# The last 96 gate and up rows of a mixture-of-experts layer, repacked into one full weight tile and one tile of high and low weights

### What does this kernel compute?

```
C, S, D = 16, 256, 256          # N = 4096 tokens
F, E, K, CAP_FACTOR = 352, 16, 2, 1.25
def _mlp(h, wg, wu, wd):
    return jax.nn.silu(h @ wg) * (h @ wu) @ wd
cap = int(np.ceil(CAP_FACTOR * N * K / E))     # 640 rows of an expert
expert_outputs = jax.vmap(_mlp)(expert_inputs, w_gate, w_up, w_down)
return x + _mlp(x, sw_gate, sw_up, sw_down) + output_tokens
```

### What was edited?

The third tile (f = 2) is computed differently. Its 96 gate rows are 32 + 64 and its 96 up rows the same. The last 64 gate rows and the last 64 up rows stand beside each other in one full tile: 6 matmuls into the gate bank, gate in partitions 0 to 63 and up in 64 to 127. The other 32 gate and 32 up rows, high and low weights beside each other (4 x 32 = 128), make the tile into the up bank: 2 matmuls by high x of all 128 columns and 2 by low x of the high 64. That is 10 matmuls where there were 12. The low half of this bank (partitions 64 to 127) is copied to SBUF by ACT, added to the high half by DVE, then ACT takes silu of the 32 gate rows, and DVE does two multiplications, one of 64 rows and one of 32. The weight split of a gate and up matrix becomes three pieces instead of one on each of ACT and DVE, and the last down rows are loaded by two DMAs in the swapped order. The shared weights are split in the attention stage in five pieces where there were three.

```diff
@@ -964,8 +964,8 @@
                         if at["sums"] == (c, i - 1):
                             act.wait_ge(router.sums_ps, k + 1)
                             router.copy_places(sums_bank())
-                    for k in {(C - 1, 7): (0,), (C, 1): (1, 2)}.get((c, i), ()):
-                        act.wait_ge(sw_loaded, 64)
+                    for k in {(C - 1, 7): (0, 1, 2), (C, 1): (3, 4)}.get((c, i), ()):
+                        act.wait_ge(sw_loaded, 80)
                         whole, high, low = shared_w.pieces(0, *shared_w.shared())[k]
                         A_(high, whole, ACT.Copy).then_inc(sw_high, 1)
                     if (c, i) == (C + 1, 3):
@@ -1154,16 +1154,17 @@
                         if at["gates"] == (c, i):
                             router.gates(dve, link, k)
                     if (c, i) == (C, 0):
-                        shared_low(0)
+                        for k in range(shared_w.GU):
+                            shared_low(k)
                     if (c, i) == (C + 1, 1):
-                        shared_low(1)
+                        shared_low(3)
                     if (c, i) == (C + 1, 4):
                         last_y()
                         high, low_ = shared_w.first_x()
                         dve.wait_ge(first_hi, 1)
                         TT(low_, y_t[:, :, 0:low_.shape[2]], high.bitcast(F32), ALU.subtract)
                         dve.wait_ge(router.list_ps, router.LISTED)
-                        shared_low(2)
+                        shared_low(4)
 
         @block.tensor
         def _(pe):
@@ -1643,6 +1644,7 @@
         E, D, F = self.w_gate.shape
         self.E, self.DT, self.FT, self.F, self.D = E, D // P, -(-F // P), F, D
         self.rest = F - (self.FT - 1) * P
+        self.tail = P // 2
         self.gu_cols = self.DT * 2 * F
         self.cols = self.gu_cols + self.FT * D
         self.raw = sb("raw", [P, 2, self.cols])
@@ -1655,7 +1657,10 @@
     def region(self, k):
 
         at, mid = 2 * self.cols * k, 2 * self.cols * k + 2 * self.gu_cols
-        return (self.split[:, at:mid].rearrange("p (l t g f) -> p l t g f", l=2, t=self.DT, g=2),
+        cut = at + 4 * self.DT * (self.F - self.rest + self.tail)
+        gu = (self.split[:, at:cut].rearrange("p (l t n) -> p l t n", l=2, t=self.DT),
+              self.split[:, cut:mid].rearrange("p (t n) -> p t n", t=self.DT))
+        return (gu,
                 self.split[:, mid:at + 2 * self.cols].rearrange("p (l t d) -> p l t d", l=2, t=self.FT))
 
     def region_flat(self, k):
@@ -1681,13 +1686,26 @@
         for k, w in ((0, wg), (1, wu)):
             sp.dma_start(gu[:, :, k], w.rearrange("(t p) f -> p t f", p=P)).then_inc(done, 16)
         sp.dma_start(dn[:, 0:self.FT - 1], wd[0:full].rearrange("(t p) d -> p t d", p=P)).then_inc(done, 16)
-        sp.dma_start(dn[0:self.rest, self.FT - 1], wd[full:]).then_inc(done, 16)
+        cut = self.F - self.tail
+        sp.dma_start(dn[0:self.tail, self.FT - 1], wd[cut:]).then_inc(done, 16)
+        sp.dma_start(dn[self.tail:self.rest, self.FT - 1], wd[full:cut]).then_inc(done, 16)
+
+    GU = 3
 
     def pieces(self, b, gu, dn):
+
 
         rgu, rdn = self.views(b)
         r, f = self.rest, self.FT - 1
-        return [(rgu, gu[:, 0], gu[:, 1]), (rdn[:, 0:f], dn[:, 0, 0:f], dn[:, 1, 0:f]),
+        whole, last = self.F - self.rest, self.F - self.tail
+        (main, narrow), n = gu, 2 * (self.rest - self.tail)
+        return [
+            (rgu[:, :, :, 0:whole],) + tuple(main[:, l, :, 0:2 * whole].rearrange("p t (g f) -> p t g f", g=2)
+                                             for l in range(2)),
+            (rgu[:, :, :, last:],) + tuple(main[:, l, :, 2 * whole:].rearrange("p t (g f) -> p t g f", g=2)
+                                           for l in range(2)),
+            (rgu[:, :, :, whole:last],) + tuple(narrow[:, :, n * l:n * (l + 1)].rearrange("p t (g f) -> p t g f", g=2)
+                                                for l in range(2)), (rdn[:, 0:f], dn[:, 0, 0:f], dn[:, 1, 0:f]),
                 (rdn[0:r, f], dn[0:r, 0, f], dn[0:r, 1, f])]
 
 
@@ -1733,10 +1751,13 @@
     R = [(t + 1) // 2 for t in NT]
     NX = [XB if is_expert(i) else int(i > 0) for i in range(NU)]
 
+    H, FULL = weights.tail, F - weights.rest
+    SUMS = [sum(j % FT == FT - 1 for j in range(k)) for k in K]
+
     def before(counts):
         return [sum(counts[:i]) for i in range(NU + 1)]
 
-    GU, DN, XN = before(K), before(R), before(NX)
+    TS, GU, DN, XN = before(SUMS), before(K), before(R), before(NX)
     XP = before([XB if is_expert(i) else 0 for i in range(NU)])
     TURN = {3: (0, 1), 5: (2,)}
     LAST = unit_of(E - 1)
@@ -1761,6 +1782,7 @@
         x_ps, x_hi, x_lo = sem("x_ps"), sem("x_hi"), sem("x_lo")
         gu_ps, sg_ready, hf_ready = sem("gu_ps"), sem("sg_ready"), sem("hf_ready")
         hh_ready, hl_ready = sem("hh_ready"), sem("hl_ready")
+        tail_low, tail_sums = sem("tail_low"), sem("tail_sums")
         d_ps, yb_ready, h_done = sem("d_ps"), sem("yb_ready"), sem("h_done")
         gw_hi, gw_lo, dw_hi, dw_lo = sem("gw_hi"), sem("gw_lo"), sem("dw_hi"), sem("dw_lo")
         w_in, g_in, sent = [[sem(f"{s}{b}") for b in range(2)] for s in ("w_in", "g_in", "sent")]
@@ -1821,13 +1843,25 @@
                     f = j % FT
                     q = GU[i] + j
                     need(pe, hf_ready, q - 1)
-                    for g, bank in ((0, GB), (1, UB)):
-                        m = 0
+                    main, narrow = gu
+                    gate, up = psum[GB + q % 2], psum[UB + q % 2]
+                    parts = [(dt, l, r) for dt in range(DT) for l, r in PARTS]
+                    x = [x_view(i, r)[:, :, c0:c0 + cw] for r in range(2)]
+                    if f < FT - 1:
+                        for g, bank in ((0, gate), (1, up)):
+                            for m, (dt, l, r) in enumerate(parts):
+                                at = FULL * g + f * P
+                                last = mm(bank[:, 0:cw], main[:, l, dt, at:at + P], x[r][:, dt], start=(m == 0),
+                                          stop=(m == len(parts) - 1))
+                    else:
+                        for m, (dt, l, r) in enumerate(parts):
+                            mm(gate[:, 0:cw], main[:, l, dt, 2 * FULL:], x[r][:, dt], start=(m == 0),
+                               stop=(m == len(parts) - 1))
+                        mm(up[:, 0:cw], narrow[:, 0], x[0][:, 0], start=True, stop=False)
                         for dt in range(DT):
-                            for l, r in PARTS:
-                                last = mm(psum[bank + q % 2][0:FW[f], 0:cw], gu[:, l, dt, g, f * P:f * P + FW[f]],
-                                          x_view(i, r)[:, dt, c0:c0 + cw], start=(m == 0), stop=(m == 3 * DT - 1))
-                                m += 1
+                            mm(up[0:H, 0:cw], narrow[:, dt, 0:H], x[1][:, dt], start=False, stop=False)
+                        for dt in range(1, DT):
+                            last = mm(up[:, 0:cw], narrow[:, dt], x[0][:, dt], start=False, stop=(dt == DT - 1))
                     last.then_inc(gu_ps, 1)
                     if is_expert(i) and is_expert(i + 1):
                         for k in TURN.get(j, ()):
@@ -1903,18 +1937,19 @@
 
             def gate_up_high(n):
                 i = unit_of(n)
-                act.wait_ge(w_in[n % 2], 64 * (n // 2 + 1))
+                act.wait_ge(w_in[n % 2], 80 * (n // 2 + 1))
                 if n == 0:
                     act.wait_ge(router.list_ps, T // router.QT)
                 if n >= 2:
                     act.wait_ge(gu_ps, GU[i - 1])
-                whole, high, _ = weights.pieces((n + 1) % 2, *weights.expert(n))[0]
-                A_(high, whole, ACT.Copy).then_inc(gw_hi, 1)
+                for whole, high, _ in weights.pieces((n + 1) % 2, *weights.expert(n))[:weights.GU]:
+                    last = A_(high, whole, ACT.Copy)
+                last.then_inc(gw_hi, 1)
 
             def down_high(n):
                 if n >= 2:
                     act.wait_ge(d_ps, DN[unit_of(n) - 1])
-                for whole, high, _ in weights.pieces((n + 1) % 2, *weights.expert(n))[1:]:
+                for whole, high, _ in weights.pieces((n + 1) % 2, *weights.expert(n))[weights.GU:]:
                     A_(high, whole, ACT.Copy).then_inc(dw_hi, 1)
 
             def rows_out(i):
@@ -1948,7 +1983,15 @@
                             x_high(i + 1, 1)
                         act.wait_ge(gu_ps, q + 1)
                         need(act, hf_ready, q - 1)
-                        A_(sg[0:FW[f], q % 2, 0:cw], psum[GB + q % 2][0:FW[f], 0:cw], ACT.Silu).then_inc(sg_ready, 1)
+                        rows = P if f < FT - 1 else H
+                        if f == FT - 1:
+                            A_(sg[H:, q % 2, 0:cw], psum[UB + q % 2][H:, 0:cw], ACT.Copy).then_inc(tail_low, 1)
```

(26 more changed lines are left out.)

### What does the profiler show before the change?

One profiled execution on the slowest core, in us unless ns is written; L12 is line 12 of the kernel. 1 busy time (PEld: TensorE's weight loads), 2 busy tenths in 40 slices (PEclk: granted clock), 3 DMA queues, 4 the chain that ended last, 5 costly groups with the idle time before them and its releaser, 6 DMA issues. The chain is left out here.

```text
span 895.8 us, 19608 instructions
## 1 busy us (share of the span) xinstructions
PE 809.3 (90%) x7206; PEld 696.6 (78%) x7206; DVE 616.2 (69%) x1352; ACT 485.2 (54%) x1080; POOL 506.4 (57%) x650
## 2 busy tenths in 40 slices
PE   4265699999999999999898898999999999999998
PEld 3265577777777677777565778999999999999887
DVE  6999356688888989988754686665565565464276
ACT  5555222677676666666554233565665665665432
POOL 1999223425544547764456754367777777773700
PEclk9676798899999999999887699999999999999999
DMA  9333488676866565555302302266777667662582
GB/s 307 106 67 73 105 127 93 108 107 99 148 102 96 84 93 85 86 85 86 51 15 72 110 1 61 85 133 156 126 138 169 122 129 182 120 126 31 59 282 95
DMA packets 107527, 96.72 MB, mean 108 GB/s; under 512 B 30024, under 2 KB 104616, under 8 KB 107432
## 3 DMA queue, kind: packets, MB, share of 16 engines
q1 hardware_dynamic: 90584, 73.66, 39.2%
q0 software_dynamic: 15360, 21.15, 14.8%
q10 hardware_dynamic: 1488, 0.66, 0.4%
HBM read 40.99 MB, written 28.65 MB: 78 GB/s over the span
## 5 line engine op out<-in xcount | busy, mean ns | idle before, releaser
L1828 PE MATMUL bank<-xt,split 128*128 128x320 f32 (+4 forms) x1440 | 239.3, 324 | 3.8 <-DVE xt L1977 1.7
L1828 PEld LDWEIGHTS bank<-xt,split 128*128 128x128 f32 (+1 forms) x1440 | 217.6, 181 | 15.8 <-issue 4.8
L1025 DVE TENSOR_REDUCE mx<-bank 128x2 f32<-128x512 f32 x256 | 164.7, 686 | 44.3 <-PE bank L1210 43.8
L955 ACT ACTIVATE pr<-bank 128x512 f32<-128x512 f32 x256 | 139.7, 598 | 43.1 <-PE bank L1214 42.0
L2059 DVE TENSOR_TENSOR hf<-bank,sg 128x320 f32<-128x320 f32 (+5 forms) x123 | 63.6, 517 | 140.2 <-ACT sg L1951 138.2
L2115 POOL DMA_INDIRECT sum_scratch<-yb,sum_row x75 | 119.4, 1592 | 49.9 <-ACT yb L1930 31.9
L1951 ACT ACTIVATE sg<-bank 128x320 f32<-128x320 f32 (+5 forms) x123 | 56.7, 461 | 125.4 <-PE bank L1828 122.4
L1859 PE MATMUL bank<-split,hid 128*128 128x256 f32 (+1 forms) x1008 | 124.5, 283 | 0.0
L1859 PEld LDWEIGHTS bank<-split,hid 128*128 128x128 f32 (+1 forms) x1008 | 121.2, 189 | 0.5
L2106 POOL DMA_INDIRECT xg<-y_scratch,sum_row x80 | 86.2, 1077 | 54.7 <-issue 19.8
L1210 PE MATMUL bank<-split 48*128 48x256 f32 x512 | 101.2, 312 | 10.4 <-DVE mx L1025 6.0
(11 more groups left out here) (227 smaller groups left out, 1365.0 us busy)
## 6 DMA issues: line engine op xcount, KB each, us to landing
split<-raw SPq DMA_DIRECT2D x189, 128.0 KB, 4.8
raw<-in_L_ffn_w_gate_dram SPq DMA_DIRECT2D x16, 352.0 KB, 3.6
raw<-in_L_ffn_w_up_dram SPq DMA_DIRECT2D x16, 352.0 KB, 4.2
sum_scratch<-zero SPq DMA_DIRECT2D x1, 4736.0 KB, 17.6
y_scratch<-y SPq DMA_DIRECT2D x16, 256.0 KB, 3.0
raw<-in_L_ffn_w_down_dram SPq DMA_DIRECT2D x16, 256.0 KB, 4.8
h_scratch<-h_out SPq DMA_DIRECT2D x30, 128.0 KB, 2.7
out_dram<-h_tok SPq DMA_DIRECT2D x7, 512.0 KB, 4.1
```

The lines of the kernel that those rows point to most:

```text
L955: A_(pr[:, 2 * (i % 4) + k].rearrange("p t s -> p (t s)"), psum[S2B + k], ACT.Exp, scale=SCALE).then_inc(p_ready, 1)
L1025: nc.vector.tensor_reduce(mx[:, :, 2 * j + k], psum[S1B + k].rearrange("p (t s) -> p t s", t=QT), AX.X, ALU.max).then_inc(s1_max, 1)
L1828: last = mm(psum[bank + q % 2][0:FW[f], 0:cw], gu[:, l, dt, g, f * P:f * P + FW[f]], x_view(i, r)[:, dt, c0:c0 + cw], start=(m == 0), stop ...
```

### How long did it take before?

| | before |
|---|---|
| median of 3 runs | 893.38 us |
| profiled execution, its own time | 897.56 us |
| span of the profiled execution | 895.8 us |
| PE busy | 809.3 us (90%), 7206 matmuls |
| PE weight loads (PEld) busy | 696.6 us (78%) |
| DVE busy | 616.2 us (69%) |
| ACT busy | 485.2 us (54%) |
| L1828, gate and up matmuls | 1440, 239.3 us busy |
| L1859, down matmuls | 1008, 124.5 us busy |
| L2059, DVE hf = up bank x sg | 123, 63.6 us busy |
| L1951, ACT silu | 123, 56.7 us busy |

### What happened to the run time?

Change in run time: +2.9%.

The kernel after takes 919.69 us (median of 4 runs, 916.22 to 921.0), the kernel before 893.46 us in the same comparison. The ratio is 1.0291 (95% interval 1.0254 to 1.0329), so the change costs 26 us. The forecast had the side right and the size wrong: it said 903 us, range 893 to 911.

What follows compares the result with a forecast made beforehand. Where the experts run, TensorE was taken to bound the kernel. 14 us lost in 16 experts, less 3.9 us kept in the shared units: 893.4 + 14 - 4 = 903.5 us, predicted as 903 us, range 893 to 911.

Steps and rivals of the forecast that it cites:

- the side: Whole kernel: slower, given a chance of 0.80, against 0.13 for faster and 0.07 for same.
- The main cause: Third tile's path to hf becomes copy, add, silu, two multiplications across ACT and DVE; PE waits about 1.5 us per expert.
- The worth of the removed matmuls: Experts save 10.3 us, shared units 3.4 and some 0.5 us; with nothing else the gain would be 14 us.
- The wait in an expert: Before the fifth tile PE waits about 1.5 us once in each expert; net some 0.9 us lost in each.
- a path 1.8 us longer: Third tile, experts: add 0.49, second silu 0.44, second multiplication 0.49, weight split in three pieces an estimated 0.4 us.
- 0.57 us of slack: Before the change, third tile's hf was ready at 701.71 and PE came to the fifth tile at 702.28.
- PE there 0.3 us earlier: At an expert's fifth tile PE arrives 0.3 us earlier, which was counted into its wait of about 1.5 us.
- The shared units: The down product follows the third tile and hides the longer path, so their 3.9 us stay gained.
- All experts were taken to be alike: Each of the 16 experts was charged the same net loss of some 0.9 us, 14 us in all.
- The sum: Whole kernel: 893.4 us, plus 14 lost in the experts, less 4 gained in the shared units, is 903.5 us.
- 9.62 us of work in a window of 19.40 us: Expert window: PE busy in all 19.40 us, DVE 9.62 and ACT 11.48 us, so removed matmuls and new PE waits count.

### Why the prediction had the side right and the size wrong

**The main cause, which the forecast named.** The third tile of every chunk got a longer path from matmul to released bank: a copy on ScalarE (ACT), an add on VectorE (DVE), a second silu, a second multiplication. TensorE (PE), which was busy without a gap in the steady experts, now waits in each of them, mostly for this tile, and that costs more than the removed matmuls give. Put alone on the old kernel, with its 12 matmuls in every third tile, this path took the time from about 895 to 919.57 us; with the copy, the add and the waits between the engines alone taken from the new kernel it took 894.24 us instead of 919.69.

**The worth of the removed matmuls** was forecast as 14 us if nothing else changed. Right: leaving two matmuls out of each third tile of the old kernel, and nothing else, gave 881.19 us, 14 us less. (An expert gave 0.60 us, not the 0.64 of the forecast.)

**The wait in an expert** was forecast at 1.5 us, from a path 1.8 us longer, 0.57 us of slack and PE there 0.3 us earlier; net 0.9 us lost. The net is right: in the experts between the first and the last two, the time from one to the next (the period) grew from 16.99 to 17.96 us. But it is right with two sizes off that cancel, which is luck. The path from the end of the first tile to hf of the third grew by 1.54 us and not by 1.8: for the weight split in three pieces 0.4 us had been put in, and between the second tile's multiplication and what follows the split the trace shows 0.14 us more (711.51 - 709.43 = 2.08 against 700.58 - 698.64 = 1.94 us). So PE waits for 1.3 us at the fifth tile, counted from PE's starts. And it waits for another 0.2 us at the sixth, for the fourth tile's multiplication, which the forecast did not name.

All four removed matmuls were credited to an expert, and PE's earlier arrival at the fifth tile charged as more waiting. That comes to what the trace shows: the path leaves PE at the end of the first tile and returns at the fifth, so the two matmuls removed in between win nothing, and only those of the second chunk count. With the same small instructions on both, packed tiles of 10 matmuls and old tiles of 12 differed by 0.30 us in a period.

**The shared units** were forecast to keep their gain of 3.9 us, because there the down product follows the third tile and hides the longer path. This step failed, and it is the largest part of the miss. The first block with its 4 shared units, up to the transposes of the first expert, took 2.7 us longer, and the last five 2.8 us: 5.5 us lost instead of 3.9 us won. The down product does hide a path of some 4 us, but DVE comes to it late. In the last block it adds the gathered rows to the result (L2059) in the same queue, and the first of these waits for its DMA ahead of the third tile's add. The timeline of the kernel after there (start us, us, engine, line, op; in brackets idle time before it and what ended it):

```profile
876.87 0.69 DVE L2059 TENSOR_TENSOR h_tok<-h_tok,raw 128x512 f32<-128x512 f32 x1 [3.27 <-DMA raw<-sum_scratch]
877.59 0.68 DVE L2103 TENSOR_TENSOR sg<-bank,sg 64x512 f32<-64x512 f32 x1
878.30 0.63 ACT L1993 ACTIVATE sg<-sg 32x512 f32<-32x512 f32 x1 [4.54 <-DVE sg L2103]
878.96 0.69 DVE L2111 TENSOR_TENSOR hf<-bank,sg 64x512 f32<-64x512 f32 x1 [0.69 <-ACT sg L1993]
879.67 0.68 DVE L2112 TENSOR_TENSOR hf<-sg 32x512 f32<-32x512 f32 x1
...
880.41 3.02 PE L1854 MATMUL bank<-xt,split 128*128 128x512 f32 x12 [0.88 <-DVE hf L2112]
...
884.85 1.65 PE L1858 MATMUL bank<-xt,split 128*128 128x512 f32 x6 [1.42 <-DVE hf L2108]
```

The old kernel had that DMA wait too (3.29 us), but behind it came one multiplication and not four dependent steps of 0.63 to 0.69 us, and PE did not wait. The first block lost in a like way, at one wait for hf that the old kernel did not have:

```profile
526.22 2.60 PE L1858 MATMUL bank<-xt,split 128*128 128x512 f32 x6 [2.22 <-DVE hf L2108]
```

Behind this wait the granted clock was 0.57 for 3 us, and the ten matmuls of this tile took 530.20 - 526.22 = 3.98 us where those of the next shared unit take 544.73 - 542.35 = 2.38: 1.6 us more. What each of the two blocks lost is read from one trace of each kernel.

**All experts were taken to be alike.** The first and the last were not. Behind the first expert's tiles stands the down product of a shared unit of only two row tiles (18 matmuls, 2.38 us, instead of 45 and 5.5 us); it is too short to hide the second chunk's path, and PE waited 2.03 us for the next x, where it had waited 0.25 us: with the fifth tile's wait 2.75 us more up to the second expert. In the last expert no transposes stand ahead of the fifth tile, PE waited 1.91 us, and then the granted clock fell. The stretch from the last expert but one, with its own wait, up to the next shared unit grew by 4.2 us. Three experts at 0.9 us each had been in the sum, and they took 7.0 us.

**The sum.** Over the forecast there are 9.4 us from the shared units, 4.3 us from these three experts and 0.9 us from the 13 others, less 1.8 us by which the part ahead of the layer ran shorter in the profiled execution: 12.8 us. The forecast's terms before rounding, 16 times 0.9 less 3.9, are 10.5 us, and the span grew by 23.3. The range's upper end of 911 us allowed for none of the two large terms.

**The deeper reading that was missed.** The forecast argued from VectorE's (DVE's) 9.62 us of work in a window of 19.40 us, as if that left it free. The window is longer than an expert, which took 16.99 us, and in the nine microseconds that serve the tiles DVE was busy for 8.31 of 9.26 us before the change. In such a stretch added work cost in both places that were tried. A copy and an add of like length put behind the release of the banks, where nothing waits for them, still cost 11.5 us (894.24 to 905.74 us), and the real ones, ahead of it, 14 us more. The three-piece weight split with a second silu and a second multiplication, on the old tiles, cost 0.8% (901.6 against 894.61 us). And with the new kernel's low weights made two tiles later, the wait at the fifth tile fell from 1.3 to 0.2 us, but the time rose to 927.21 us, since the next x and the second chunk's add then came late.

The size of one added step was right: the multiplications and the add of 320 columns took 483 to 493 ns on average, with 128, 64 or 32 partitions alike. The Trainium skill, page "VectorE: DVE Perf Modes", section on the TRN2 errata, gives (N + 151) / 0.96 ns for a float32 tensor_tensor; by it 320 columns are an estimated 491 ns, and the trace agrees.

### What carries over to other kernels?

When one engine sets the pace without a gap, its neighbours' slack must be read in the few microseconds in which they serve it, and not as a share of the period: list the in-order queue of each between the release of one buffer and the next, and put the new instructions there. Packing two narrow tiles into one saves matmuls in proportion, but each half that has to be aligned, added or treated apart costs whole instructions on the other engines, whose time did not fall with fewer partitions. Check the units that are unlike the rest (the first, the last, the short one) on their own: here they and the shared units made the miss.

### What did the runs show of the hardware that was not expected?

**The clock fell after a wait of 1.9 us, and not after one of 2.0.** The windows of the kernel after around the fifth tile of the last expert (window, its length, busy us of PE, PEld, DVE, ACT and POOL with their counts, granted clock, DMA share, GB/s), and in the last row a stretch from the second expert on:

```profile
837.70:840.70 3.00, 1.09 (x8) 0.93 (x7) 2.41 (x5) 2.44 (x6) 1.55 (x1) 0.99 0.62 69
840.70:843.70 3.00, 3.00 (x13) 3.00 (x12) 1.93 (x6) 0.80 (x2) 0.00 (x0) 0.50 0.14 24
843.70:846.70 3.00, 3.00 (x24) 2.98 (x24) 1.19 (x3) 1.72 (x4) 0.00 (x0) 0.94 0.00 0
579.40:597.00 17.60, 16.51 (x120) 16.01 (x121) 12.36 (x28) 11.36 (x28) 6.03 (x6) 1.00 0.32 100
```

PE, at 2.4 GHz, stood still for 1.91 us, and then the granted clock was 0.50, that is 1.2 GHz, for 3 us. Twelve matmuls took 842.42 - 839.77 = 2.65 us where they otherwise take 1.76, and the next six 1.60 us where they otherwise take 0.88: the wait cost 1.6 us more than itself. The Trainium skill, page "TensorE: Matmul & The Clock Gate", part 1, names the same two levels. The run with the low weights made later waited 1.9 us at this place and showed 0.65 in the following 3 us; the run with the longer path alone waited 1.6 us and stayed at 1.00. But the length of the wait alone does not decide it: in this same trace PE stood still for 2.03 us up to 579.41, and the clock stayed at 1.00 behind it. And at the second shared unit PE waited 1.74 us in the kernel before, and the clock then was 0.58 for 3 us, while with two matmuls fewer in every third tile it waited 1.81 us there and stayed at 1.00. What decides stays open.

**Cutting an instruction costs a fixed part.** The weight split of 1408 columns took 1.61 us on DVE in one piece and 1.75 us in three, on ACT 1.37 and 1.55 us: 0.07 and 0.09 us for each instruction more. The section on the TRN2 errata of the Trainium skill's page "VectorE: DVE Perf Modes" says that operations of VectorE and ScalarE with their source in SBUF pay a fixed extra latency in each instruction; the trace agrees in kind. Instructions in a row overlap in the trace, which keeps the price of one more low: in the kernel after the split starts on DVE at 709.84, when the multiplication before it, from 709.43 and 0.49 us long, has 0.08 us to go.
